# Three routed feed-forward layers around an attention layer: beta of full jobs added by an accumulating DMA

**Trace summary.** The page is one execution under the profiler, slowest core; times in us unless marked ns, Lnnn a source line. Parts: engine busy times, 40 slices in busy tenths (PEclk is TensorE's granted clock), DMA queues, the critical chain, the costliest instruction groups (busy, mean ns, idle before and its releaser), DMA issues.

```text
span 2441.9 us, 27702 instructions
## 1 busy us (share of the span) xinstructions
PE 2390.1 (98%) x11223; PEld 1986.1 (81%) x11223; DVE 990.6 (41%) x1360; ACT 871.4 (36%) x1235; POOL 377.7 (15%) x332
## 2 busy tenths in 40 slices
PE   8999999999999999999999999999999999999995
PEld 5878888888888888888888888888888888888884
DVE  5764434222333343223343342224333322257867
ACT  4564323222434332223243232223433322236662
POOL 2686000000000000000000000000100000007897
PEclk9999999999999999999999999999999999999998
DMA  6452111211011112110211111012111111152212
GB/s 228 170 182 78 69 37 50 87 52 52 35 70 52 52 52 74 47 52 26 96 40 47 52 59 61 37 52 87 52 52 38 67 52 52 35 195 87 86 70 91
DMA packets 42192, 175.39 MB, mean 72 GB/s; under 512 B 5698, under 2 KB 10306, under 8 KB 27476
## 3 DMA queue, kind: packets, MB, share of 16 engines
q1 hardware_dynamic: 36452, 144.26, 16.7%
q0 software_dynamic: 5616, 29.36, 3.2%
HBM read 145.82 MB, written 27.79 MB: 71 GB/s over the span
## 4 chain that ended last, share of the span: by engine, by line
PE 97%; DVE 1%; issue 1%; POOL 1%; DMA 0%; ACT 0%; POOLq 0%; DVEq 0%; ACTq 0%
PE pair L71 23%; PE pair L73 23%; PE pair L72 23%; PE pair L1233 2%; PE pair L1225 2%; PE pair L1226 2%; PE pair L1234 2%; PE pair L1232 2%; PE pair L1224 2%; PE pair L616 2%; PE pair L614 2%; PE pair L615 2%; PE pair L542 2%; PE pair L1201 1%; PE pair L1185 1%; PE pair L612 1%
## 5 line engine op out<-in xcount | busy, mean ns | idle before, releaser
L1596 DVE TENSOR_TENSOR h_lo<-g,h_hi 128x512 fp32r<-128x512 f32 x256 | 179.4, 701 | 745.0 <-ACT h_hi L1426 744.6
L1424 ACT ACTIVATE g<-pair,bias_cols 128x512 f32<-128x512 f32 x256 | 176.6, 690 | 648.0 <-PE pair L73 411.7
L71 PE MATMUL pair<-h_hi,w_hiB 128*128 128x512 f32 x1024 | 399.0, 390 | 0.0
L73 PE MATMUL pair<-h_hi,w_loB 128*128 128x512 f32 x1024 | 398.4, 389 | 0.0
L72 PE MATMUL pair<-h_lo,w_hiB 128*128 128x512 f32 x1024 | 398.4, 389 | 0.0
L71 PE MATMUL pair<-o_hi,w_hiA 128*128 128x512 f32 x768 | 299.1, 390 | 0.0
L73 PE MATMUL pair<-o_hi,w_loA 128*128 128x512 f32 x768 | 298.8, 389 | 0.0
L72 PE MATMUL pair<-o_lo,w_hiA 128*128 128x512 f32 x768 | 298.7, 389 | 0.0
L1379 ACT ACTIVATE w_hiB<-w_raw 128x2048 fp32r<-128x2048 f32 x36 | 69.1, 1919 | 529.4 <-PE pair L73 504.9
L1819 POOL COPY acc<-xr 128x1024 f32<-128x1024 f32 x16 | 16.0, 1039 | 1349.7 <-PE pair L1262 1349.7
L72 PEld LDWEIGHTS pair<-h_lo,w_hiB 128*128 128x128 f32 x1024 | 192.3, 188 | 39.7
(11 more groups left out here) (291 smaller groups left out, 4180.4 us busy)
## 6 DMA issues: line engine op xcount, KB each, us to landing
w_raw<-in_units_a SPq DMA_DIRECT2D x32, 1024.0 KB, 5.0
w_raw<-in_units_b SPq DMA_DIRECT2D x32, 1024.0 KB, 4.8
w_raw<-in_units_c SPq DMA_DIRECT2D x16, 1024.0 KB, 4.8
x<-stage SPq DMA_DIRECT2D x32, 256.0 KB, 2.1
x_tok<-x SPq DMA_DIRECT2D x12, 512.0 KB, 7.6
last_wd_raw<-in_w_packed SPq DMA_DIRECT2D x12, 512.0 KB, 3.7
x<-first_x SPq DMA_DIRECT2D x5, 1024.0 KB, 3.8
w_raw<-fold_m SPq DMA_DIRECT2D x4, 1024.0 KB, 6.8
```

Of the source, the lines that this page charges most:

```text
L71: pe.matmul(out, lh, rh, start=(i == 0), stop=False)
L73: last = pe.matmul(out, ll, rh, start=False, stop=(i == len(terms) - 1))
L1424: act.activation(g[q % 2][:], bank[q % 4], ACT.Gelu, bias=bias_at).then_inc(gelu_done, 1)
L1596: v.tensor_tensor(h_lo[:, j, cols(n)], g[q % 2][:], h_hi[:, j, cols(n)].bitcast(F32), ALU.subtract).then_inc(hlo_done, 1)
```

**Old kernel.**

| what | value |
|---|---|
| time before, median of 3 runs | 2444.33 us (2443.78 to 2446.78) |
| span of the profiled execution | 2441.9 us |
| PE busy | 2390.1 us, 98% of the span |
| DVE busy | 990.6 us, 41% |
| ACT busy | 871.4 us, 36% |
| POOL busy | 377.7 us, 15% |
| chain that ended last | PE 97%, DVE 1%, issue 1%, POOL 1% |

**Reference program.**

```python
def ffn(x, role, W_down, b_down, W_up, b_up, gamma, beta):      # layers 0, 2, 3
    h = gelu(x @ W_down[role] + b_down[role])                   # 512 -> 256
    y = x + (h @ W_up[role] + b_up[role])                       # 256 -> 512
    yn = (y - mean(y)) / sqrt(var(y) + 1e-5)                    # over the 512 features
    return yn * gamma[role] + beta[role]

x = ffn(x, role, layer 0 weights)
x = attention_and_mlps(x)
x = ffn(x, role, layer 2 weights)
x = ffn(x, role, layer 3 weights)
```

**Patch.** A table `wide` in DRAM (in the buffer `mid`, which was not used) holds the nine rows of beta, each repeated four times to 2048 elements; one DMA at the start fills it. For a full job, where GpSimd does all of it, the two additions become one DMA from the table, issued by GpSimd, that adds to the tile in SBUF. Who waited for the additions of a full job now waits for this DMA. In `last` the scatter of a full job moves from the end of its own step into the next, ahead of the next job's multiplies. Mixed jobs and the last four jobs (14 and 16 full) keep their additions.

```diff
+    def wait_whole(self, eng, j):
+        if self.octet[j]:
+            eng.wait_ge(self.beta_in, 16 * (self.UB[j] + 1))
+        else:
+            eng.wait_ge(self.add_done, self.MB[j + 1])
...
     def sp_store(self, sp, j):
         at = JOBS[j][1]
-        sp.wait_ge(self.add_done, self.GB[j + 1])
+        self.wait_whole(sp, j)
...
                 else:
-                    pe.wait_ge(self.add_done, self.GB[j - NP + 1])
+                    self.wait_whole(pe, j - NP)
...
+    def pool_beta(self, pool, j, role):
+        if self.UB[j]:
+            pool.wait_ge(self.beta_in, 16 * self.UB[j])
+        pool.wait_ge(self.mul_done, self.GB[j + 1])
+        pool.dma_start(self.x[j % NP][:].rearrange("p t n -> p (t n)"),
+                       self.wide[bass.ds(role + ROLES * self.layers[j // NP], 1), :].broadcast_to([P, GT * D]),
+                       accum_op=ALU.add).then_inc(self.beta_in, 16)
...
     def pool_gain_shift(self, pool, j, parts=None, left=0):
+        whole = parts is None and JOBS[j % NP][0]
...
+        if whole:
+            self.pool_beta(pool, j, roles[0])
+            return
         for at, i in enumerate(parts):
...
         if self.NL == 1 or j < n:
-            pool.wait_ge(self.add_done, self.GB[j + 1])
+            self.wait_whole(pool, j)
...
+            sp.dma_start(wide[0:3 * ROLES, :].rearrange("r (t n) -> r t n", t=GT),
+                         first_args["rows_packed"][:, 2:3, :].broadcast_to([3 * ROLES, GT, D])).then_inc(first.gain_in[0], 16)
...
                 if s == 0:
-                    v.wait_ge(first.add_done, first.GB[NP])
+                    for j in (LAST - 2, LAST):
+                        first.wait_whole(v, j)
+                    for j in (LAST - 1, LAST - 3):
+                        first.wait_whole(v, j)
...
                 if j >= 2:
                     last.pool_rstd_shift(pool, j - 2)
+                if j - 4 >= NP and last.octet[j - 4]:
+                    last.pool_scatter(pool, j - 4)
                 if j in (11, 12):
                     last.pool_split_mixed(pool, 1, 2 * (j - 11))
                 if j >= 3:
                     last.pool_gain_shift(pool, j - 3)
                 if j == 11:
                     last.pool_split_mixed(pool, 1, 1)
-                if j >= 3:
-                    if j - 3 >= NP:
-                        last.pool_scatter(pool, j - 3)
+                if j - 3 >= NP and not last.octet[j - 3]:
+                    last.pool_scatter(pool, j - 3)
```

More of the change, by code:

```diff
@@ L359, in __init__ @@
     def __init__(self, nc, ctx, tag, consts, routed, layers, small, at, bank, src, dst, src_rows, dst_rows,
-                 w_packed, rows_packed, stores, shared=None):
+                 w_packed, rows_packed, stores, wide, shared=None):
         self.consts, self.routed, self.layers, self.src, self.dst = consts, routed, layers, src, dst
@@ L363, in __init__ @@
         self.w_packed, self.rows_packed = w_packed, rows_packed
+        self.wide = wide
         self.NL = len(layers)
@@ L448, in __init__ @@
         self.add_done = sem("add_done")
+        self.beta_in = sem("beta_in")
         if shared:
@@ L810, in pool_gain_shift @@
         roles = self.roles_of(pool, j)
-        pool.wait_ge(self.gain_in[l], 16 * ROLES)
+        pool.wait_ge(self.gain_in[l], 16 * (ROLES + (self.NL == 1)))
         for i in parts:
@@ L850, in pool_scatter @@
         if self.NL == 1 or j < n:
-            pool.wait_ge(self.add_done, self.GB[j + 1])
+            self.wait_whole(pool, j)
         elif j < n + 2:
-            pool.wait_ge(self.add_done, self.GB[n] + (1 if j == n else 3))
+            pool.wait_ge(self.add_done, self.MB[n] + (1 if j == n else 3))
             pool.wait_ge(self.last_add, (self.HALF, self.HALF + self.T[n + 2] + 1)[j - n])
@@ L946, in both_rows @@
             return a, a.rearrange("a (t n) -> (a t) n", n=D)
+        wide = last_args["mid"]
         half = 4 * KD * 512
@@ L958, in program @@
             pairs, both_rows(first_args["src"]), both_rows(first_args["dst"]), per_job(oct_row, tok_src), per_job(oct_rank, tok_rank),
-            first_args["w_packed"], first_args["rows_packed"], STORES)
+            first_args["w_packed"], first_args["rows_packed"], STORES, wide)
         o = places["o_hi"]
@@ L968, in program @@
             pairs, both_rows(last_args["src"]), both_rows(last_args["dst"]), per_job(oct_rank, tok_live), per_job(oct_row, tok_dst),
-            last_args["w_packed"], last_args["rows_packed"], [p % 2 for p in range(NP)], first)
+            last_args["w_packed"], last_args["rows_packed"], [p % 2 for p in range(NP)], wide, first)
         assert o + 2 * half + 4 * six <= places["first_c"] + half
@@ L1879, in ffn_layers @@
 def ffn_layers(nc, tag, consts, layers, src, mid, dst, w_packed, rows_packed, w_raw, fold=None):
-    asked[tag] = {"src": src, "dst": dst, "w_packed": w_packed, "rows_packed": rows_packed, "fold": fold}
+    asked[tag] = {"src": src, "mid": mid, "dst": dst, "w_packed": w_packed, "rows_packed": rows_packed, "fold": fold}
     if tag == "last":
```

**Effect.** The kernel needs nearly the same time, 0.21% more.

| what | before | after |
|---|---|---|
| time, median of 12 runs each | 2444.14 us (2443.28 to 2446.78) | 2449.38 us (2446.30 to 2452.43) |
| ratio of after to before | | 1.0021, 95% interval 1.0014 to 1.0028 |
| span of the profiled execution | 2441.9 us | 2445.3 us |
| time of the profiled execution | | 2446.99 us, one of the shortest of the twelve |
| POOL busy | 377.7 us | 311.0 us |

GpSimd does 67 us less work, and the kernel is 5.2 us slower.

The account below looks back on a forecast made before the run. TensorE was taken to bound nearly the whole span, except the end, where GpSimd works unbroken. About 11 us of added cycle in four jobs, less some 4 us of slack, gave +7 us: 2451 us, range 2438 to 2467.

Parts of the forecast that it names:

- GpSimd's lateness: At the end of the last layer: GpSimd works unbroken, and its lateness reaches the end; ScalarE waits 3.98 us for job 15's rstd.
- The landing: Beta DMA of a full job in the last layer, issue to landing: estimated 9 us, with break-even at 6.1 us.
- GpSimd's cycle: Full jobs of the last layer: 8.0 us plus the landing, a cycle of 17 us against 14.13 us before.
- Lateness: Four full jobs of the last layer: 2.9 us more for each, about 11 us.
- Slack: At the end: some 4 us of the 11 us is free, as the wait of ScalarE would begin later.
- Layer 0: First layer: stores and scatters only move later by a few microseconds, where they have ten or more to spare.

**Why the prediction was right, and where its steps missed.**

The forecast was 2451 us, slower; measured were 2449.4 us, ratio 1.0021 (1.0014 to 1.0028). The main cause is the one it named: GpSimd stands still for the landing of the accumulating DMA ahead of each scatter of a full job in the last layer (20.4 us in four waits). With the scatters moved one job further, so that it waits for no landing, the kernel took 2444.2 us, as before the change; with the DMA in layers 2 and 3 alone the same move took it from 2450.8 to 2444.9. The kernel before, with no such DMA, took 2449.2 us when GpSimd was made to wait for two of its scatters, though there most of it came by ScalarE holding TensorE, a way that the change does not take. But the forecast had only one of the two ways by which the waits reach the end, GpSimd's lateness; the other is TensorE's. That the number came so near is partly luck, as a lateness put too high stood in for terms that were missing.

- **The landing.** 9 us were estimated. The median was 8.4 us, and 8.9 us for the last four. The Trainium skill, Collectives: The Full Stack, Part 3, says of ReduceScatter that it runs at half the rate of AllGather because its add in the DMA path needs two source reads. These runs don't show whether that is the reason here: 8.4 us is 1.8 times the 4.8 us of a scatter of 1 MB, but only 1.1 times the 7.4 us that a gather of 1 MB, which also writes to SBUF, took before.
- **GpSimd's cycle.** A multiply every 17 us was forecast, the landing and 8.0 us; it was 15.8 us in the mean of four full jobs, and 16.0 with the DMA in layers 2 and 3 alone. The time to landing already holds the issue (about 1 us), and the role was loaded without time of its own, so 2.2 us were counted on top that the wait covers; some 1.0 us of idle time around the issue and the scatter was left out.
- **Lateness.** About 11 us in four jobs were forecast, 2.9 us for each. The cycle of before was 14.2 us in the mean, so four jobs lost 6.4 us, and 7.3 us with the DMA in layers 2 and 3 alone. The profile of the change shows only 3.9 us of lateness at the rstd of job 15, since that execution had begun layer 2 4.7 us ahead; with the DMA in layers 2 and 3 alone, in an execution without such a lead, it was 8.8 us.
- **Slack.** Some 4 us of the lateness were taken as free, in a wait of ScalarE. The only wait of ScalarE that the forecast showed, 3.98 us, is its wait for GpSimd's rstd of job 15; a later rstd lengthens it, and it grew to 5.4 us. The slack is ScalarE's next wait, 4.7 us for VectorE before, which shrank to 2.9 us (1.6 with the DMA in layers 2 and 3 alone). The slack was also seen at ScalarE only, and another path has less: GpSimd's multiplies and additions of job 15 come later by all of it, and VectorE's last operations run beside them, where four of them take 7.8 us and not 2.7. With TensorE's register loads ahead of the last mixed job moved away, rstd of job 15 5.4 us late put the last scatter 2.9 us later than before. The Trainium skill, SBUF — State Buffer, "SBUF: two separate sides", says that VectorE with two inputs from SBUF and GpSimd share a pair of ports under an exclusive lock; the trace agrees: 2.7 us of VectorE's work beside 4.9 us of GpSimd's took 7.8.
- **What was missing.** TensorE lost time of its own: its loads of roles into registers took up to 1.8 us, and not 0.3, while the beta DMA moved data. It stood still for 3.0 us ahead of the last mixed job (0.6 before), with the granted clock at the 1.2 GHz level for 3.4 us behind, and for 1.75 us (0.49 before) ahead of the first mixed job of layer 2. With the DMA in layers 2 and 3 alone TensorE ended 5.5 us later than before, and this chain came last: the last scatter was 6.4 us later. Yet the stall ahead of the last mixed job is not needed for the loss: with these loads moved away the kernel took 2450.4 us, as GpSimd's lateness then held the end. GpSimd's closing drain also grew, from 4.56 to 5.87 us: 1.3 us of the loss that no wait explains.
- **Layer 0.** The forecast said that there stores and scatters only move later and cost nothing. The beta DMA in layer 0 alone took 2445.1 us, ratio 0.9998 (0.9989 to 1.0008): it held in the median. Single executions spread over 7.4 us, and why some run ahead there was not settled.

What stays open: how the loss divides between the two chains, and whether TensorE's stall would by itself hold the time at 2449 us if GpSimd did not wait. The kernel with later scatters lost both the waits and the stall at the last mixed job, and the case between was not run.

**What to carry to other kernels.**

Work handed from an engine to a DMA is worth nothing if the same engine then waits for the landing in its program order; count the cycle as work, issue to landing, and the next step, and put as many steps between as the landing needs (here two, where one cost 5 us). Look for a chain's slack at every engine that it feeds, also at one that only works beside it. A single profiled execution can run ahead or behind from an earlier stage (here by 4.7 us), so take lateness from the start of the stage. When two late chains meet at the end, taking one away shows nothing until the other is gone, so test each alone.

**What the runs showed that was not expected.**

- Register loads from SBUF slow down beside DMA: 0.30 us undisturbed, mostly 0.8 to 0.9 us (at most 1.2) beside a store or scatter of 1 MB alone, up to 1.8 us beside the accumulating DMA alone, and up to 1.6 us with no accumulating DMA where a store, gathers and loads ran at once. ScalarE's loads were hit in the same way (1.6 and 1.7 us beside the accumulating DMA).
- GpSimd's closing drain grew with the number of beta DMAs: 4.56 us with none, 5.05 with 6, 5.38 with 10, 5.87 with 16, which is 0.08 us for each.
- After the same 2.17 us of idle time at the start of layer 2 TensorE's granted clock stayed at 2.4 GHz in the profile of before, and fell to 1.2 GHz for 3.4 us (2192.64 to 2196.05) in that of after. Behind the stall ahead of job 4 it fell with the DMA in layers 2 and 3 alone, and did not in the profile of the whole change (1.8 us of idle time in both).
